# Four small edits in a fused four-layer transformer kernel: score order, a bank, a bound, a scale

**Trace summary.** The page is one execution under the profiler, slowest core; times in us unless marked ns, Lnnn a source line. Parts: engine busy times, 40 slices in busy tenths (PEclk is TensorE's granted clock), DMA queues, the critical chain, the costliest instruction groups (busy, mean ns, idle before and its releaser), DMA issues.

```text
span 60.0 us, 1398 instructions; the slowest of 8 cores (59.1 to 60.0 us)
## 1 busy us (share of the span) xinstructions
PE 56.2 (94%) x555; PEld 46.2 (77%) x555; DVE 27.2 (45%) x82; ACT 31.7 (53%) x76; POOL 8.7 (15%) x30
## 2 busy tenths in 40 slices
PE   4999999999999999999999999979999999999940
PEld 1318974998899999899883798959787489799930
DVE  0142489403682654660769910550157960122720
ACT  2693270961869707507824394297656096385400
POOL 3445002300000005566000000000210000042000
PEclk9999999999999999999999999999999999999999
DMA  0668497999998000000000000000000000000001
GB/s 0 107 148 230 97 220 153 282 258 322 307 316 287 22 0 0 11 0 5 0 0 5 0 0 11 0 0 0 0 0 0 0 0 11 0 0 0 0 0 44
DMA packets 2342, 4.25 MB, mean 71 GB/s; under 512 B 416, under 2 KB 1184, under 8 KB 2336
## 3 DMA queue, kind: packets, MB, share of 16 engines
q1 hardware_dynamic: 2160, 4.14, 25.3%
q10 hardware_dynamic: 144, 0.03, 0.3%
q0 software_dynamic: 32, 0.00, 0.0%
HBM read 4.10 MB, written 0.07 MB: 70 GB/s over the span
## 4 chain that ended last, share of the span: by engine, by line
PE 89%; DVE 5%; issue 1%; ACT 0%
PE psum L656 84%; PE psum L678 2%; PE psum L673 1%; DVE k_round L527 1%; DVE xhat L487 1%; PE psum L684 1%; DVE bn L464 1%; DVE xa L497 1%; DVE hT L504 1%; DVE x_out L651 0%; ACT x L387 0%; DVE mv L467 0%
## 5 line engine op out<-in xcount | busy, mean ns | idle before, releaser
L656 PE MATMUL psum<-hT,w 128*128 128x128 f32 x54 | 7.8, 284 | 0.2 <-DVE hT L504 0.2
L656 PEld LDWEIGHTS psum<-ident_r,neg_max 128*128 128x128 f32 x48 | 5.9, 189 | 2.6 <-DVE neg_max L536 1.5
L536 DVE TENSOR_REDUCE neg_max<-psum 128x4 fp32r<-128x512 f32 x12 | 7.5, 683 | 0.7 <-PE psum L656 0.5
L656 PEld LDWEIGHTS psum<-hT,w 128*128 128x128 f32 x54 | 6.7, 191 | 0.8 <-DVE hT L504 0.6
L656 PE MATMUL psum<-ident_r,neg_max 128*128 128x128 f32 x48 | 6.6, 282 | 0.0
L290 POOL TENSOR_TENSOR rstd<-base,minus_half 128x1 f32<-128x1 f32 x4 | 2.2, 559 | 27.0 <-DVE base L475 24.4
L371 ACT ACTIVATE probsT<-psum 128x512 f32<-128x512 f32 x8 | 4.1, 600 | 3.8 <-PE psum L656 3.8
L656 PE MATMUL psum<-const-bfloat16-1.0 128*128 128x512 bf16 x10 | 4.4, 601 | 0.8 <-PEq L1060 0.8
L544 DVE TENSOR_TENSOR att<-psum,inv_sums 128x128 f32<-128x128 f32 x3 | 0.9, 292 | 8.2 <-PE psum L656 5.4
L656 PE MATMUL psum<-probsT,const 128*32 128x128 f32 x96 | 3.8, 276 | 0.0
L656 PE MATMUL psum<-probsT,v_pad 128*32 128x128 f32 x96 | 3.7, 273 | 0.0
(11 more groups left out here) (148 smaller groups left out, 110.5 us busy)
## 6 DMA issues: line engine op xcount, KB each, us to landing
w<-weights SPq DMA_DIRECT2D x3, 512.0 KB, 8.9
w<-weights SPq DMA_DIRECT2D x3, 256.0 KB, 5.2
w<-weights SPq DMA_DIRECT2D x2, 384.0 KB, 8.5
w<-weights SPq DMA_DIRECT2D x1, 320.0 KB, 4.5
w<-weights SPq DMA_DIRECT2D x1, 192.0 KB, 3.7
const<-constants SPq DMA_DIRECT2D x1, 136.0 KB, 2.5
w<-weights SPq DMA_DIRECT2D x1, 128.0 KB, 3.5
const<-constants SPq DMA_DIRECT2D x1, 68.0 KB, 3.5
```

The costliest lines, as they stand in the source:

```text
L536: nc.vector.tensor_reduce(neg_max[:, g * NI:(g + 1) * NI], bank(g, BANK).rearrange("p (i k) -> p i k", i=NI), AX.X, ALU.max, negate=True). ...
L656: return nc.tensor.matmul(out, lhsT, rhs, start=start, stop=stop)
```

**Starting point.**

| | before |
|---|---|
| time, median of 3 runs | 61.79 us (61.65 to 61.82) |
| time of the profiled execution | 61.74 us |
| its span | 60.0 us (other cores from 59.1 us) |
| PE matmul busy | 56.2 us, 94% |
| PE weight load busy | 46.2 us, 77% |
| ScalarE (ACT) busy | 31.7 us, 53% |
| VectorE (DVE) busy | 27.2 us, 45% |
| GpSimd (POOL) busy | 8.7 us, 15% |
| chain that ended last | PE 89%, DVE 5%, issue 1% |
| granted TensorE clock | 1.0 on six cores, 0.998 on two |

**Computes.**

```python
# layer 0: adaLN, grouped-query attention (16 heads of 8), GELU MLP, gated
x = x + g1 * attn(_ln(x) * (1 + sc1) + sh1)
x = x + g2 * mlp(_ln(x) * (1 + sc2) + sh2)
# layer 1: linear attention
q = softmax(q, axis=-1); k = softmax(k, axis=1)      # over features / over tokens
y = q @ (k^T v)                                      # by head
x = x + gate_msa * (silu(layer_norm(y) * (1 + scale) + shift) @ out_W + out_b)
# layer 2: modulated layer norm, attention, GELU MLP
xn = _modulate(_layernorm(x, ln2_w, ln2_b), shift_f, scale_f)
x = residual + gelu(xn @ w1 + b1) @ w2 + b2
# layer 3: RMS norm with a bound, masked attention, gated SiLU MLP
norm = max(norm2(x) * 128 ** -0.5, 1e-6)
h = x / norm * norm_w * scale + shift
```

**Patch.** In layer 0 the transposed scores are made in the group order 0, 1, 3, 2. In layer 1 the context is made in bank 7, and the wait for the reading of the condition's products moves behind it. In layer 3 the sum of squares goes from ScalarE directly to GpSimd; a tiny constant sits in a 129th column of x, so that the sum is never zero, and the bound on the root becomes a minimum in the multiplication that makes `hT`. In layer 2's second norm the scale is multiplied into the weights `up2` by GpSimd, and `xa` is a plain copy.

```diff
+ROOT3_MAX = (D * EPS3 * EPS3) ** -0.5
+TINY = 1e-15
...
-        x = sb("x", [T, D])
+        x_and_tiny = sb("x_and_tiny", [T, D + 1])
+        x = x_and_tiny[:, 0:D]
...
-        square = sb("square", [128, D])
+        square = sb("square", [128, D + 1])
...
+        w_up2 = sb("w_up2", [D, FC, D])
...
             def root(which):
 
-                pool.wait_ge(var_ready, norm_no(which))
-                nc.gpsimd.tensor_tensor(rstd[:, :], base[:, :], minus_half[:, :], ALU.pow).then_inc(rstd_ready, 1)
+                if which[0] == "3":
+                    pool.wait_ge(sum_sq_ready, ("3a", "3m").index(which) + 1)
+                    of = sum_sq
+                else:
+                    pool.wait_ge(var_ready, norm_no(which))
+                    of = base
+                nc.gpsimd.tensor_tensor(rstd[:, :], of[:, :], minus_half[:, :], ALU.pow).then_inc(rstd_ready, 1)
...
+            nc.gpsimd.memset(x_and_tiny[:, D:], TINY).then_inc(tiny_made, 1)
...
+            wait_weights(pool, "up2")
+            pool.wait_ge(max_ready, NR * ATTENTIONS.index(2) + 1)
+            n = NORMS.index("2m")
+            nc.gpsimd.tensor_scalar(w_up2[:, :, :].rearrange("p c d -> p (c d)"), w[:, WCOL["up2"]], mod_a[:, n:n + 1], None, ALU.mult)\
+                .then_inc(w_up2_ready, 1)
             root("3a")
...
-                    nc.scalar.activation(square[:, :], bank(STREAM), ACT.Square, accum_out=sum_sq[:, :]).then_inc(sum_sq_ready, 1)
+                    nc.scalar.activation(square[:, :], bank(STREAM, D + 1), ACT.Square, accum_out=sum_sq[:, :]).then_inc(sum_sq_ready, 1)
...
-            def squares_base(which):
-
-                dve.wait_ge(sum_sq_ready, ("3a", "3m").index(which) + 1)
-                nc.vector.tensor_scalar(base[:, :], sum_sq[:, :], D * EPS3 * EPS3, None, ALU.max).then_inc(var_ready, 1)
-
...
-                    if which != "1a":
+                    if which not in ("1a", "2m"):
                         dve.wait_ge(mod_ready, mod_no(which))
-                    nc.vector.tensor_scalar(xa[:, :], tokens, scale, None, ALU.mult).then_inc(xa_ready, 1)
+                    if which == "2m":
+                        nc.vector.tensor_copy(xa[:, :], tokens).then_inc(xa_ready, 1)
+                    else:
+                        nc.vector.tensor_scalar(xa[:, :], tokens, scale, None, ALU.mult).then_inc(xa_ready, 1)
...
-                    nc.vector.tensor_tensor(hT[:, :], roots, xa[:, :], ALU.mult).then_inc(hT_ready, 1)
+                    if which[0] == "3":
+                        nc.vector.scalar_tensor_tensor(hT[:, :], roots, ROOT3_MAX, xa[:, :], ALU.min, ALU.mult).then_inc(hT_ready, 1)
+                    else:
+                        nc.vector.tensor_tensor(hT[:, :], roots, xa[:, :], ALU.mult).then_inc(hT_ready, 1)
...
-            nc.vector.scalar_tensor_tensor(context[:, :], bank(6), k_inv[:, :], const_of("blocks"), ALU.mult, ALU.mult)\
+            nc.vector.scalar_tensor_tensor(context[:, :], bank(7), k_inv[:, :], const_of("blocks"), ALU.mult, ALU.mult)\
                 .then_inc(context_ready, 1)
...
-            squares_base("3a")
             modulate("3a")
...
-            squares_base("3m")
             modulate("3m")
...
-                mm(bank(STREAM), ident, x[:, :], stop=False)
+                if (kind, layer) in (("down", 2), ("out", 3)):
+                    pe.wait_ge(tiny_made, 1)
+                    mm(bank(STREAM, D + 1), ident, x_and_tiny[:, :], stop=False)
+                else:
+                    mm(bank(STREAM), ident, x[:, :], stop=False)
...
-                for g in range(NR):
+                for g in (0, 1, 3, 2) if a == 0 else range(NR):
                     if g == 2:
                         pe.wait_ge(v_ready, a + 1)
...
-                wait_weights(pe, f"up{layer}")
+                if layer == 0:
+                    wait_weights(pe, "up0")
+                else:
+                    pe.wait_ge(w_up2_ready, 1)
                 for c in range(FC):
-                    mm(bank(c), wcol(f"up{layer}", c), hT[:, :], start=False).then_inc(up_done, 1)
+                    mm(bank(c), wcol("up0", c) if layer == 0 else w_up2[:, c, :], hT[:, :], start=False).then_inc(up_done, 1)
...
             pe.wait_ge(v_lin_ready, 1)
-            pe.wait_ge(cnd_ready, 1)
-            mm(bank(6), exp_k[:, :], v_lin[:, :]).then_inc(lin_done, 1)
+            mm(bank(7), exp_k[:, :], v_lin[:, :]).then_inc(lin_done, 1)
...
             mm(bank(2), vcol("c").broadcast_to([128, T]), ident).then_inc(c_spread, 1)
+            pe.wait_ge(cnd_ready, 1)
             condition(6, 0, "cond2m")
```

More of the change, by code:

```diff
@@ L187, in build @@
         half_made, ones_made, ident_r_made = sem("half_made"), sem("ones_made"), sem("ident_r_made")
+        tiny_made = sem("tiny_made")
         v_zeroed, eps_made = sem("v_zeroed"), sem("eps_made")
@@ L202, in build @@
         x_biased_ready, out_ready, xa_ready = sem("x_biased_ready"), sem("out_ready"), sem("xa_ready")
+        w_up2_ready = sem("w_up2_ready")
         diag_down0_ready, c_spread = sem("diag_down0_ready"), sem("c_spread")
```

**Predicted.** The prediction took TensorE, busy for 94% of the span, to bound the kernel. Its terms, 0.08 + 0.10 + 0.06 + 0.06 - 0.03 = 0.27 us, took 61.79 us to 61.52 us, range 61.30 to 61.80 us.

**Outcome.** Change in run time: -0.54%.

| | before | after |
|---|---|---|
| time, median of 20 runs | 61.81 us (61.58 to 62.08) | 61.45 us (61.24 to 63.11) |
| ratio after/before | | 0.9946, 95% interval 0.9930 to 0.9962 |
| time of the profiled execution | 61.74 us | 61.72 us |
| its span | 60.0 us | 59.9 us |
| PE matmul busy | 56.2 us | 55.9 us |

A forecast was written before the change was run, and what follows sets the result against it.

The forecast's parts named there:

- Layer 1: Context's weight load, without the wait for the condition's products, starts about 0.1 us earlier and what follows moves along: 0.10 us gained.
- Layer 2: Second norm: scaling of xa (0.35 us) becomes a plain copy (0.29 us) directly ahead of hT and up matmuls: 0.06 us gained.
- Layer 3's first norm: Attention: root comes about 0.2 us earlier, but the mask matmul occupies TensorE until about 43.65 us; only 0.06 us gained.
- Layer 3's second norm: Ahead of the last MLP: gate matmuls hold TensorE until 53.93 us, nothing won; bound inside the multiplication may cost 0.03 us.
- Layer 0: Transposed scores: fourth group put ahead fills the third's wait for the gate_a copy; VectorE's maxima soon bind: 0.08 us gained.
- The rival: TensorE's order absorbs earlier operands everywhere; longer multiplication costs 0.06 us in both last-layer norms: 61.91 us, no separate chance given.

**Why the prediction was right, and which terms were off.**

The prediction was 61.52 us, a gain of 0.27 us; measured were 61.45 us and a ratio of 0.9946, a gain of 0.33 us, and by the stretches between instructions 0.376 us. The direction and the range (61.30 to 61.80 us) were right, and so was the main ground: TensorE is busy for 94% of the span, so a part gains what it takes from TensorE's waiting. The main cause of the gain is two shortened hand-overs to TensorE. Layer 1's context matmul no longer waits for VectorE to read the condition's products (0.132 us). Layer 3's root reaches TensorE about 0.18 us earlier, which shortened the two norms by 0.110 and 0.042 us. Layer 2's plain copy gave 0.059 us and layer 0's order 0.035 us. Undoing the parts one at a time lost 0.132, 0.118 and 0.043, 0.060 and 0.034 us in the same stretches, in all 0.39 us, so the parts add up and hardly touch each other.

One cost is missing in the prediction: it says that a part is worth only TensorE's idle time, and leaves out that a weight load that comes late delays the result of its matmul as well. In layer 3 that was worth 0.051 us and 0.042 us, nearly a quarter of the whole gain. That the sum came out within 0.11 us all the same is in part luck: layer 0 was counted 0.045 us too high, which made up for half of the missing 0.093 us.

**Layer 1, predicted 0.10 us, measured 0.132 us.** The step was right: v_lin, the operand of the context's matmul, was ready 0.18 us before that matmul's weight load, and the load now starts 0.06 us after it. With the old bank and the wait put back, the stretch from hT to the context was 2.88 us for 2.75 us and nothing else moved. The count was 0.03 us low.

**Layer 2, predicted 0.06 us, measured 0.059 us.** Right: a copy (0.29 us) for a scaling (0.35 us) directly ahead of hT. With the scaling put back, 0.386 us for 0.326 us. GpSimd's 1.58 us for the weights ran 6.5 us ahead of need.

**Layer 3's first norm, predicted 0.06 us, measured 0.110 us.** The prediction saw that the mask matmul, which stands ahead of the root's spread, holds TensorE, and counted only the idle time behind it. That term was right: the spread starts 1.195 us after the squares' start, where it was 1.254 us, 0.059 us earlier, and in the trace after it follows the mask matmul's start by 0.22 us. The prediction left out that the root is itself loaded into TensorE as weights. While the root was the last to arrive, load and matmul started together, at 43.71 us, and the matmul took 0.32 us; hT followed 0.36 us after that start. With the root there in time the load (0.13 us) runs under the mask matmul, the matmul takes 0.27 us, and hT follows after 0.31 us. So a little over half of the gain is TensorE's idle time, and the rest, 0.051 us, is the hidden load. With VectorE's bound put back alone the stretch was 1.622 us and load and matmul again started together, while the new multiplication stayed; so the root's arrival, not the other edits of the layer, is what gained.

The Trainium skill, "TensorE: Matmul & The Clock Gate", section "Part 2: What happens when you issue a matmul", says that the engine can pull a weight load ahead of the matmuls in flight, when the row groups don't conflict or the load goes to a background weight buffer, while the matmuls keep their order. The trace agrees with the second case: load at 42.45 us under the mask matmul that began at 42.36 us, matmul at 42.58 us. The same page of the Trainium skill names the background buffer again in its Part 3, section "The mechanism", but the list there has loads overlap only where the row groups differ. Here both matmuls use all 128 rows and the load still ran 0.13 us ahead, so the measurement decides against that line.

**Layer 3's second norm, predicted +0.03 us, measured -0.042 us.** This step was wrong in its sign. It said that the gate matmuls hold TensorE anyway, so that nothing is won, and that the minimum inside the multiplication may lengthen hT. The start of the spread did stay, 1.25 us after the squares in both kernels (52.68 to 53.93 us, and 51.50 to 52.75 us). But its load went under the gate matmuls, and the matmul took 0.27 us instead of 0.31 us. And the minimum is free: with it left out hT took the same 0.29 us and the stretches stayed.

**Layer 0, predicted 0.08 us, measured 0.035 us.** The step was: the third of four groups of score matmuls waits for ScalarE to copy gate_a out of its bank, and the fourth group, put ahead, fills that wait, until VectorE's maxima bind. Both are real, but the wait was worth less. The four groups of transposed scores lie on four strips of rows and run side by side, two matmuls each. Before, groups 2 and 3 both came behind the wait, and their second matmuls started 0.778 and 0.814 us after the first matmul of all. Now only group 2 does, and its second matmul, the last of all, starts at 0.780 us. So placing one group ahead of the wait saves one step of 0.036 us, not a share of 1.40 us. Nearly all of it reaches the end of the attention, but no more could: right behind it VectorE's maxima bind. With the wait for the copy of gate_a taken away altogether (the gate's product left out), the first probabilities came 0.157 us earlier and the sums of the probabilities, which follow them, not at all: the matmuls that subtract the maxima end 0.71 us after the maxima in both kernels.

The Trainium skill, "TensorE: Matmul & The Clock Gate", section "Part 3: Packing small matmuls — row/col tiling", describes matmuls on different strips of 32 rows as running concurrently. The trace agrees: four groups of 512 columns, eight matmuls of 0.59 to 0.69 us each, took 1.21 us together in the kernel that doesn't wait for the copy of gate_a, and the first three strips started within 0.014 us.

**The rival**, 61.91 us because TensorE's own order absorbs the earlier operands and the longer multiplication costs 0.06 us twice, did not come true. TensorE's order did absorb a part: the root comes about 0.18 us earlier in both norms of layer 3, and the spread starts 0.059 us earlier in the first and no earlier in the second. Nothing was absorbed in layers 1 and 2, and the multiplication is not longer.

**What to carry to other kernels.**

Where a small result is turned or spread by TensorE, it is a weight load as well as a matmul: if it arrives early enough for its load to run under the matmul ahead, the load is hidden, which here was worth 0.05 us in one norm and 0.04 us in another where the matmul could start no earlier. Price a wait by what starts behind it, not by the share of a group's time: matmuls on separate row strips overlap, and one of four was worth 0.04 us of 1.40 us. And when the gain is a few tenths of a per cent, compare stretches between two instructions on every core: behind the first attention they repeated to 0.01 us here, where the time varied by 0.5 us. Take the differences from starts in nanoseconds where each is a few hundredths of a microsecond.

**What the runs showed of the hardware.**

- VectorE took 0.29 us for a 128x128 product of PSUM and SBUF operands with and without a minimum against a constant in the same instruction. A scaling from PSUM by a per-partition scalar took 0.35 us, a plain copy 0.29 us.
- A matmul that spreads a 128x1 column took 0.31 to 0.32 us from its start when its weight load started with it, and 0.27 us when the load had run ahead. VectorE's instruction on its result started 0.35 to 0.36 us after the matmul's start in the first case, and 0.31 us after it in the second.
- A weight load on TensorE began 0.06 us after the VectorE copy that it waited for had ended; the same load, when it waited for VectorE's reading of the condition's products, began 0.11 to 0.12 us after that one's end.
- The moment at which a core reached the attention of layer 0 differed by up to 1.2 us among the eight cores in one execution (7.14 to 8.30 us), more than the change moved.
